# Two-layer gated network on one core: the norm ahead of the second layer's attention placed one slot earlier, and the last group stored in four blocks

## The chip, the core and the metric

The kernel runs on one core of a Trainium2 chip. The metric is the device time of one execution in microseconds. Its engines are TensorE (PE in the profile), VectorE (DVE), ScalarE (ACT), GpSimd (POOL) and SyncE (SP), which issues the DMAs of this part. Each works through its own list of instructions in order and waits on semaphores for the others.

## What is computed

Two layers act on `x` of 2 x 1024 tokens with 512 features. Each layer has an attention part and a feed-forward part, each behind a layer norm with a modulation, and each added back through a gate:

```python
h = _layernorm(x) * (1 + ca) + sa
x = x + ga * L0_attn(h)        # a gated delta-rule scan over time, 64 states
h = _layernorm(x) * (1 + cb) + sb
x = x + gb * L0_ffn(h)         # ternary weights, hidden 2048, silu(gate) * up, rms norm
h = _layernorm(x) * (1 + ca) + sa
x = x + ga * L1_attn(h)        # time mixing, k, v, r products, a wkv scan, output product
h = _layernorm(x) * (1 + cb) + sb
x = x + gb * L1_ffn(h)         # integer weights, hidden 1408, silu(gate) * up
```

## The kernel before

**Tiling.** The tokens are cut into four groups of 512 (`NG = 4`, `TG = 512`), each kept in SBUF as `xs[i]` with four blocks of 128 tokens (`NJ = 4`). The backbone of the kernel is the feed-forward work of both layers, cut into 108 tiles `t`: 16 hidden tiles for each group in the first layer (t = 0 to 63), then 11 for each group in the second (t = 64 to 107). For a tile, PE makes the gate half and the up half of the hidden values (`projected(t, 0)` and `projected(t, 1)`, L1482, eight 128x512 matmuls each, into the banks `pg[0]` and `pg[1]`) and, one tile later, the product back to features (`product(t - 1)`, L1496, eight matmuls into the four banks `pd`). ACT takes the tanh of the gate half (`gate_tanh`, L2064). DVE multiplies (`gate_product`, L1757, which frees `pg[0]`; `up_product`, L1764, which frees `pg[1]`) and, after ACT has made the high 16-bit half (`high_part`, L2071), subtracts for the low half (`low_part`, L1769), for which `product` waits.

**Slots.** Everything else is woven in between by hand. Each tile has three slots, q = 3t, 3t + 1 and 3t + 2, and each engine calls its `side(q)` in each of them. The order in time within a tile is

- PE: `projected(t, 0)`, `side(3t)`, `projected(t, 1)`, `side(3t + 1)`, `product(t - 1)`, `side(3t + 2)`;
- DVE: `gate_product(t)`, `side(3t)`, `up_product(t)`, `side(3t + 1)`, `low_part(t)`, then in tiles 17 to 38 one or two reductions over converted weights (`code_max`, L1728), then `side(3t + 2)`;
- POOL: `side(3t)`, `side(3t + 1)`, in the first layer the running sum of squares `squares(t)` (L2181), `side(3t + 2)`.

The first launch covers t = 0 to 16, then come a branch and the second launch with the rest, which begins at about 430 us of the profile.

**The norm of the second layer's attention.** It is made once for each group i, at slots counted from `ATT[i]` = 54, 110, 166 and 222 (tiles 18, 36, 55 and 74). With a = q - ATT[i], DVE runs two `norm_stats` (L1538) at a = -1 and two at a = 0, followed by `norm_sums` (L1544) and the variance (L1522). POOL takes the root at a = 0 (`root("y", i)`, L2164). DVE then writes the four rows of `xn` at a = 2 (`norm_rows`, L1550 and L1554) and sets the edge of the time shift (`edge`, L1779 to L1783). PE transposes `xn` at a = 4 to 7 (`feature_major`, L1304), one block of features in each slot. ACT brings them into `hm` at a = 4 to 7 and prepares the mixes at a = 5 to 10, DVE finishes the mixes at a = 6 to 11 (`mixes`, L1787), and from a = 10 on PE makes the k, v and r products (L1405) for four blocks of features, a block every 9 slots, and after them the output products (L1414) at a = 51 to 54. DVE adds these to `xs[i]` (`attended`, L1576 and L1534) at a = 52 to 55. As ATT rises by 56, this falls at a = -4 to -1 of the next group.

For the first norm, group 0 gets its last addition of the first layer from `residual` (L1597 and L1534) at the start of tile 17.

**The end.** After the last `product`, `residual(7, half)` scales blocks 0 and 1, adds them, then does so with blocks 2 and 3 (`tmp` has two buffers; L1594, L1534). `add_no` keeps the count of `added` after each half. SP waits for that count and stores the group's 1 MB in one DMA (`store_x`, L2224), then waits for `out_done`.

```python
for j in (2 * half, 2 * half + 1):
    gated(f, j)
for j in (2 * half, 2 * half + 1):
    dve.wait_ge(pd_free, f * NJ + j + 1)
    add_to(xs[f % NG], j)
add_no[f] = adds.n
```

Of the kernel before, what the change touches and what calls it, by code (L numbers as in the profile page):

```python
# [27 lines left out]
P = 128  # L28
# [3 lines left out]
TG = 512  # L32
NJ = TG // P
NG = B * S // TG
# [17 lines left out]
ORDER = (0, 2, 1, 3)  # L52
# [1059 lines left out]
def groups(nc, dram, keep, scan, shared, sems, ctx):  # L1112
    def sb(name, shape, dt=F32):
        return ctx.enter_context(nc.sbuf_tensor(name, shape, dt))
# [4 lines left out]
    def sem(name):  # L1119
        return ctx.enter_context(nc.semaphore(name))  # L1120
# [10 lines left out]
    xs = [sb(f"x{i}", [P, NJ, D]) for i in range(NG)]  # L1131
# [52 lines left out]
    codes_out, wi_in, wo_in, out_done = sem("codes_out"), sem("wi_in"), sem("wo_in"), sem("out_done")  # L1184
# [3 lines left out]
    d_done, pd_full, pd_free, added = sem("d_done"), sem("pd_full"), sem("pd_free"), sem("added")  # L1188
# [24 lines left out]
    ATT = [54 + 56 * i for i in range(NG)]  # L1213
# [64 lines left out]
    def bank(*key):  # L1278
        return po[use[key] % 2]
# [2 lines left out]
        return side_free[use[key] % 2]  # L1282


    root_no, var_no, add_no, code_no, roots = {}, {}, {}, {}, []
    c, adds = Count(None, steps), Count(None, added)

    norms = sorted([(PREP[f] or 0, ("x", f)) for f in range(2 * NG)] + [(ATT[i], ("y", i)) for i in range(NG)])
# [228 lines left out]
    def vector_program(dve, tiles):  # L1517
# [15 lines left out]
        def add_to(x, j):  # L1533
            adds.did(nc.vector.tensor_tensor(x[:, j], x[:, j], tmp[:, j % 2], ALU.add))  # L1534

        def norm_stats(i, j):
            adds.settle()
            c.did(nc.vector.bn_stats(stats[:, j], xs[i][:, j]))  # L1538
# [42 lines left out]
        def attention(i, j):  # L1581
            if j == 0:
                dve.wait_ge(x_in[i], 16)
            attended(i, j, 0, "a", i, j)
# [15 lines left out]
        def residual(f, half):  # L1600
            for j in (2 * half, 2 * half + 1):
                gated(f, j)
            for j in (2 * half, 2 * half + 1):
                dve.wait_ge(pd_free, f * NJ + j + 1)
                add_to(xs[f % NG], j)
            add_no[f] = adds.n

        def scan_evac(n, r):
# [37 lines left out]
        def scan_first(q):  # L1646
            if scan_step(q):
                n, r = scan_step(q)
                if r < R:
                    scan_evac(n, r)  # L1650
                else:
                    states(n)
# [208 lines left out]
        def side(q):  # L1861
            for f in range(1, NG):
                j = q - PREP[f] - 7
                if 0 <= j < NJ:
                    attention(f, j)
                    norm_stats(f, j)
            scan_first(q)
            if q:
                scan_second(q - 1)
            n, stage = section_part(q)  # L1870
            if EARLY_SECTIONS <= n < len(SECTIONS) and stage == 1:
                section(n)
            down_steps(q)
            if q in (SETTLED_AT, SETTLED_AT + 2):
                settled((q - SETTLED_AT) // 2)
            for f in range(1, 2 * NG):
                s = q - PREP[f]
                if f < NG:
                    if s == 0:
                        y_squares(f)  # L1880
                    if s == 2:
                        y_rows(f)
                    if s == 11:
                        norm_sums(("x", f))
                    s -= 10
                elif 0 <= s < 2:
                    norm_stats(f % NG, 2 * s)
                    norm_stats(f % NG, 2 * s + 1)
                    if s == 1:
                        norm_sums(("x", f))  # L1890
                if s == 3:
                    norm_rows(("x", f))
            if q == BOUND:
                second_bounds()
            if q == BOUND + 1:
                second_gates()
            if q in SUMS:
                i = SUMS.index(q)
                wait_full(dve, "sums", i)
                root_of(("sums", i), bank("sums", i)[:, 0:NJ], 1.0 / H0, fac[:, 2:3])  # L1900
            for i in range(NG):
                a = q - ATT[i]
                if -1 <= a < 1:
                    norm_stats(i, 2 * (a + 1))
                    norm_stats(i, 2 * (a + 1) + 1)
                    if a == 0:
                        norm_sums(("y", i))
                if a == 2:
                    norm_rows(("y", i))
                    edge(i)  # L1910
                if a == 8:
                    save_edge(i)
                for w, k in MIXES[a - 6] if 6 <= a < 6 + len(MIXES) else ():
                    mixes(i, w, k)
                for m in range(KD + 1):
                    p = a - FIRST - PERIOD * m
                    if m < KD:
                        if p == 0:
                            maxima(i, m)
                        if p == 3:  # L1920
                            numerators(i, m)
                        if p == 4:
                            denominators(i, m)
                        if p in (5, 6, 7):
                            outputs(i, m, p - 5)
                    if m and p in (1, 2):
                        outputs(i, m - 1, p + 2)
                if 0 <= a - FIRST - PERIOD * KD - 5 < NJ:
                    j = a - FIRST - PERIOD * KD - 5
                    attended(i, j, 2, "o", i, j)  # L1930
# [7 lines left out]
        for t in tiles:  # L1938
            f = place(t)[3]
# [215 lines left out]
    def pool_program(pool, tiles):  # L2155
        def root(*key):
            n = root_no[key]
            assert n == len(roots), key
            roots.append(key)
            if key[0] == "sums":  # L2160
                wait_freed(pool, *key)
            else:
                pool.wait_ge(var_ready, var_no[key])
            nc.gpsimd.tensor_tensor(rstd[:, n], var[:, n], power[:], ALU.pow).then_inc(rstd_ready, 1)  # L2164

        def parts(f, k):
            pool.wait_ge(h_ready, f * KD + k + 1)
            wait_freed(pool, ("x", f), k)
            nc.gpsimd.tensor_tensor(h16[f % 2][:, 1, k], hf[:, k % 2], h16[f % 2][:, 0, k], ALU.subtract  # L2169
                                    ).then_inc(hl_ready, 1)  # L2170

        def squares(t):
            _, _, m, f = place(t)
            pool.wait_ge(sq_ready, t + 1)
            if m == 1:
                if f:
                    wait_full(pool, "sums", f - 1)
                nc.gpsimd.tensor_tensor(acc[:], sqh[:, 0], sqh[:, 1], ALU.add).then_inc(acc_ready, 1)
            else:
                pool.wait_ge(acc_ready, f * ADDS + m - 1)  # L2180
                nc.gpsimd.tensor_tensor(acc[:], acc[:], sqh[:, m % 2], ALU.add).then_inc(acc_ready, 1)  # L2181

        def side(q):
            for f in range(1, 2 * NG):
                s = q - PREP[f]
                if f < NG:
                    if s == 0:
                        root("yT", f)
                    if s == 11:
                        root("x", f)  # L2190
                    s -= 10
                elif s == 1:
                    root("x", f)
                if 7 <= s < 7 + KD:
                    parts(f, s - 7)
            if q in SUMS:
                root("sums", SUMS.index(q))
            for i in range(NG):
                if q == ATT[i]:
                    root("y", i)  # L2200

        if tiles.start == 0:
            nc.gpsimd.memset(power[:], -0.5).then_inc(pool_steps, 1)
            pool.wait_ge(pool_steps, 1)
            root("yT", 0)
            root("x", 0)
            for k in range(KD):
                parts(0, k)
        for t in tiles:
            side(3 * t)  # L2210
            side(3 * t + 1)
            if t < NG * M0 and 1 <= t % M0 < M0 - 1:
                squares(t)
            side(3 * t + 2)

    def sync_program(sp, tiles):
        def load_x(i):
            g = ORDER[i]
            sp.dma_start(xs[i][:], dram["x"][g * TG:(g + 1) * TG, :].rearrange("(j p) d -> p j d", p=P)).then_inc(x_in[i], 16)

        def store_x(i):
            g = ORDER[i]
            sp.wait_ge(added, add_no[NG + i])
            sp.dma_start(dram["out"][g * TG:(g + 1) * TG, :].rearrange("(j p) d -> p j d", p=P), xs[i][:]  # L2224
                         ).then_inc(out_done, 16)
# [111 lines left out]
                if t == first_tile(NG + i + 1) + 2:  # L2337
                    store_x(i)
        if tiles.stop == TILES:
            store_x(NG - 1)  # L2340
            sp.wait_ge(out_done, NG * 16)

    def launch(tiles):
        with nc.Block() as block:
# [142 lines left out]
```

## Time and profile before

| what | value |
|---|---|
| median of 3 runs | 1219.66 us (1217.63 to 1222.06) |
| the profiled execution's own time | 1222.45 us |
| its span in the profile | 1220.30 us |
| PE busy | 1099.1 us, 90% of the span |
| DVE busy | 872.3 us, 71% |
| ACT busy | 527.3 us, 43% |
| POOL busy | 169.7 us, 14% |
| mean granted clock of PE | 0.925 of full speed |

Times in the profile are microseconds from the start of the span. A row of the timeline is a run of like instructions of one engine: the start, the time that it took, the engine, the line, what was written from what, and how many. In brackets stands the time for which the engine stood idle ahead of it and what released it. A run's length takes in the tail of its last instruction, so the next run may start a little before the sum of the two numbers. The profiled execution's own time is 2.15 us more than its span.

### The profile page before, as it was taken

The page shows a single profiled execution, that of the slowest core. Times are in us where ns is not written, and L with a number is a line of the kernel's source. Part 1 is how long each engine was busy: PE and PEld are TensorE (multiplying, and loading weights), DVE is VectorE, ACT ScalarE, POOL GpSimd, SP SyncE. Part 2 cuts the span into 40 slices and gives each one's busy share as a digit, 9 for nine tenths or more (in the row PEclk, how much of TensorE's full clock was granted, in tenths as well). Part 3 has the DMA queues.
Part 4 walks back from the last instruction along what each step waited for, and adds up shares of the span by engine and source line. Part 5 has one row for each costly group of instructions (what it writes and reads, how often), then busy time and mean ns, then how long its engine had stood idle before and what let it go on. Part 6 is the DMA issues. An engine that isn't in the chain of part 4 may idle for free. (4 is left out here: it accounts for less than half of the span.)

```text
span 1220.3 us, 13140 instructions
## 1 busy us (share of the span) xinstructions
PE 1099.1 (90%) x4432; PEld 543.0 (45%) x4432; DVE 872.3 (71%) x1602; ACT 527.3 (43%) x1102; POOL 169.7 (14%) x143
## 2 busy tenths in 40 slices
PE   7888778669998989998899899999998999999997
PEld 6546633444453434343344344444444444444443
DVE  4787764546675778877868799668898587785654
ACT  3555643235542546436326354244535163431421
POOL 3100000011110322112121131212302000200100
PEclk9756878559998999989999999999999999999999
DMA  8410110403230043213212002113020011020000
GB/s 261 174 56 35 53 35 18 173 4 108 80 121 1 18 141 97 89 58 114 76 53 70 18 27 64 40 35 100 26 68 18 1 53 35 18 70 1 1 35 35
DMA packets 47523, 75.55 MB, mean 62 GB/s; under 512 B 8320, under 2 KB 16000, under 8 KB 47328
## 3 DMA queue, kind: packets, MB, share of 16 engines
q1 hardware_dynamic: 47168, 74.62, 19.0%
q8 instruction: 36, 0.59, 0.2%
q0 software_dynamic: 288, 0.09, 0.2%
q14 instruction: 31, 0.25, 0.1%
HBM read 66.16 MB, written 8.54 MB: 61 GB/s over the span
## 5 line engine op out<-in xcount | busy, mean ns | idle before, releaser
L1482 PE MATMUL g_g<-h,wt 128*128 128x512 f16 x1728 | 400.5, 380 | 7.2 <-DVE hid L1764 3.5
L1482 PEld LDWEIGHTS g_g<-h,wt 128*128 128x128 bf16 (+1 forms) x1728 | 167.1, 98 | 225.1 <-issue 32.4
L1496 PE MATMUL g_d<-wt,parts 128*128 128x512 bf16 (+1 forms) x864 | 206.6, 382 | 5.5 <-DVE tmp L1597 2.7
L2071 ACT ACTIVATE parts<-hid 128x512 f16<-128x512 f32 x108 | 68.0, 629 | 306.7 <-DVE hid L1764 306.7
L1405 PE MATMUL g_o<-shared 128*128 128x512 f32 x384 | 180.3, 613 | 13.6 <-DVE tmp L1576 5.6
L1757 DVE SCALAR_TENSOR_TENSOR hid<-th,g_g 128x512 f32<-128x512 f32 x108 | 73.6, 681 | 137.9 <-ACT th L2064 137.7
L1496 PEld LDWEIGHTS g_d<-wt,parts 128*128 128x128 f16 x864 | 83.5, 99 | 114.9 <-issue 15.2
L2181 POOL TENSOR_TENSOR acc<-acc,sqh 128x512 f32<-128x512 f32 x52 | 77.4, 1488 | 305.8 <-ACT sqh L2077 305.8
L1405 PEld LDWEIGHTS g_o<-shared 128*128 128x128 f32 x384 | 74.0, 196 | 96.2 <-issue 71.1
L1769 DVE TENSOR_TENSOR parts<-hid,parts 128x512 f16<-128x512 f32 x108 | 89.3, 827 | 26.7 <-ACT parts L2071 26.5
L2164 POOL TENSOR_TENSOR g_rstd<-g_var,g_power 128x4 f32<-128x4 f32 x20 | 24.2, 1210 | 341.2 <-DVE g_var L1522 341.2
L1764 DVE SCALAR_TENSOR_TENSOR hid<-hid,fac,g_g 128x512 f32<-128x512 f32 x64 | 46.8, 732 | 23.4 <-PE g_g L1482 22.8
L2064 ACT ACTIVATE th<-g_g 128x512 f32<-128x512 f32 x64 | 37.7, 588 | 54.0 <-PE g_g L1482 54.0
L1414 PE MATMUL g_o<-shared 128*128 128x512 f32 x128 | 57.8, 595 | 2.3 <-DVE shared L1841 2.3
L2064 ACT ACTIVATE th<-g_g,sgate 128x512 f32<-128x512 f32 x44 | 30.1, 684 | 60.8 <-PE g_g L1482 60.8
L1832 DVE RECIPROCAL shared<-shared 128x256 f32<-128x256 f32 x32 | 55.8, 1744 | 0.0
L2169 POOL TENSOR_TENSOR h<-hf,h 128x512 f16<-128x512 f32 x32 | 42.3, 1322 | 82.9 <-ACT hf L1974 82.4
L1304 PE MATMUL g_o<-ident,xn 128*128 128x128 f32 x192 | 30.9, 288 | 15.7 <-DVE xn L1554 10.4
L2084 ACT ACTIVATE shared<-g_o 128x512 f32<-128x512 f32 x32 | 19.0, 592 | 60.0 <-PE g_o L1405 59.9
L1534 DVE TENSOR_TENSOR x<-x,tmp 128x512 f32<-128x512 f32 x64 | 42.7, 689 | 1.1
L1764 DVE SCALAR_TENSOR_TENSOR hid<-hid,sgu,g_g 128x512 f32<-128x512 f32 x44 | 32.0, 727 | 15.9 <-PE g_g L1482 15.4
L2077 ACT ACTIVATE sqh<-hid 128x512 f32<-128x512 f32 x64 | 39.3, 614 | 0.4 <-PE g_o L1394 0.3
(315 smaller groups left out, 1564.5 us busy)
## 6 DMA issues: line engine op xcount, KB each, us to landing
shared<-in_w SPq DMA_DIRECT2D x48, 256.0 KB, 2.7
x<-in_codes SPq DMA_DIRECT2D x32, 264.0 KB, 3.1
w_raw<-in_wt SPq DMA_DIRECT2D x16, 512.0 KB, 3.7
x<-in_wmod SPq DMA_DIRECT2D x7, 1024.0 KB, 5.2
wmod<-in_wmod SPq DMA_DIRECT2D x5, 1024.0 KB, 10.1
codes_f<-x SPq DMA_DIRECT2D x32, 132.0 KB, 1.7
gates<-in_x SPq DMA_DIRECT2D x4, 1024.0 KB, 8.0
x<-in_x SPq DMA_DIRECT2D x4, 1024.0 KB, 6.0
```

Of the source, the lines that this page charges most:

```text
L1405: mm = nc.tensor.matmul(dst[:], w1[:, n % 4, k], xmix[:, w, k], start=(k == 0), stop=(k == KD - 1))
L1414: mm = nc.tensor.matmul(dst[:], rw[:, k, j * P:(j + 1) * P], wo[:, k, :], start=(k == 0), stop=(k == KD - 1))
L1482: mm = nc.tensor.matmul(pg[i][:], wide[:, k, o:o + P], h16[f % 2][:, s, k], start=(s == 0 and k == 0), stop=(s == 1 and k == KD - 1))
L1496: mm = nc.tensor.matmul(pd[j][:], parts16[:, t % 3, s, j * P:(j + 1) * P], wd[:, m, :], start=(m == 0 and s == 0), stop=(done and s == 1))
L1534: adds.did(nc.vector.tensor_tensor(x[:, j], x[:, j], tmp[:, j % 2], ALU.add))
L1757: nc.vector.scalar_tensor_tensor(hid[:, t % 2], th[:], 1.0, pg[0][:], ALU.add, ALU.mult).then_inc(gate_free, 1)
L1764: nc.vector.scalar_tensor_tensor(hid[:, t % 2], hid[:, t % 2], const, pg[1][:], ALU.mult, ALU.mult).then_inc(up_free, 1)
L1769: nc.vector.tensor_tensor(parts16[:, t % 3, 1], hid[:, t % 2], parts16[:, t % 3, 0], ALU.subtract).then_inc(lo_ready, 1)
L1832: c.did(nc.vector.reciprocal(part, part))
L2064: nc.scalar.activation(th[:], pg[0][:], ACT.Tanh, scale=scale).then_inc(th_ready, 1)
L2071: nc.scalar.activation(parts16[:, t % 3, 0], hid[:, t % 2], ACT.Copy).then_inc(hi_ready, 1)
L2181: nc.gpsimd.tensor_tensor(acc[:], acc[:], sqh[:, m % 2], ALU.add).then_inc(acc_ready, 1)
```

## The change

Two things are changed. The first puts the norm ahead of the second layer's attention one slot (a third of a tile) earlier on DVE and POOL, for all four groups: statistics at a = -2 and -1, sums and root at a = -1, rows and edge at a = 1. The slots of PE and of ACT stay as they are, and so does the saving of the edge at a = 8. The second stores the last group by blocks of 128 tokens, each behind the count of `added` at its own addition, in four DMAs of 256 KB instead of one of 1 MB. The other three groups are stored as before.

```diff
@@ -1282,7 +1282,7 @@
         return side_free[use[key] % 2]
 
 
-    root_no, var_no, add_no, code_no, roots = {}, {}, {}, {}, []
+    root_no, var_no, add_no, block_no, code_no, roots = {}, {}, {}, {}, {}, []
     c, adds = Count(None, steps), Count(None, added)
 
     norms = sorted([(PREP[f] or 0, ("x", f)) for f in range(2 * NG)] + [(ATT[i], ("y", i)) for i in range(NG)])
@@ -1603,6 +1603,7 @@
             for j in (2 * half, 2 * half + 1):
                 dve.wait_ge(pd_free, f * NJ + j + 1)
                 add_to(xs[f % NG], j)
+                block_no[f, j] = adds.n
             add_no[f] = adds.n
 
         def scan_evac(n, r):
@@ -1900,12 +1901,12 @@
                 root_of(("sums", i), bank("sums", i)[:, 0:NJ], 1.0 / H0, fac[:, 2:3])
             for i in range(NG):
                 a = q - ATT[i]
-                if -1 <= a < 1:
-                    norm_stats(i, 2 * (a + 1))
-                    norm_stats(i, 2 * (a + 1) + 1)
-                    if a == 0:
+                if -2 <= a < 0:
+                    norm_stats(i, 2 * (a + 2))
+                    norm_stats(i, 2 * (a + 2) + 1)
+                    if a == -1:
                         norm_sums(("y", i))
-                if a == 2:
+                if a == 1:
                     norm_rows(("y", i))
                     edge(i)
                 if a == 8:
@@ -2196,7 +2197,7 @@
             if q in SUMS:
                 root("sums", SUMS.index(q))
             for i in range(NG):
-                if q == ATT[i]:
+                if q == ATT[i] - 1:
                     root("y", i)
 
         if tiles.start == 0:
@@ -2217,6 +2218,11 @@
         def load_x(i):
             g = ORDER[i]
             sp.dma_start(xs[i][:], dram["x"][g * TG:(g + 1) * TG, :].rearrange("(j p) d -> p j d", p=P)).then_inc(x_in[i], 16)
+
+        def store_block(i, j):
+            g = ORDER[i]
+            sp.wait_ge(added, block_no[NG + i, j])
+            sp.dma_start(dram["out"][g * TG + j * P:g * TG + (j + 1) * P, :], xs[i][:, j]).then_inc(out_done, 16)
 
         def store_x(i):
             g = ORDER[i]
@@ -2337,8 +2343,9 @@
                 if t == first_tile(NG + i + 1) + 2:
                     store_x(i)
         if tiles.stop == TILES:
-            store_x(NG - 1)
-            sp.wait_ge(out_done, NG * 16)
+            for j in range(NJ):
+                store_block(NG - 1, j)
+            sp.wait_ge(out_done, (NG - 1 + NJ) * 16)
 
     def launch(tiles):
         with nc.Block() as block:
```

## Rows read from the trace of the kernel before

**Rows 1.** Windows, second launch: us; PE, PEld, DVE, ACT, POOL busy; PEclk; DMA share; GB/s.

```profile
431.00:1210.00 779.00, 739.49 (x2941) 337.18 (x2940) 589.30 (x898) 325.96 (x551) 113.11 (x81) 0.99 0.16 51
```

**Rows 2.** Timeline of PE: start, us, what, idle before and its releaser.

```profile
440.73 1.90 PE L1482 MATMUL g_g<-h,wt 128*128 128x512 f16 x8 [0.31 <-DVE hid L1757]
...
443.20 1.90 PE L1482 MATMUL g_g<-h,wt 128*128 128x512 f16 x8 [0.58 <-DVE hid L1764]
...
447.79 0.63 PE L1304 MATMUL g_o<-ident,xn 128*128 128x128 f32 x4 [2.69 <-DVE xn L1554]
...
463.23 1.13 PE L1405 MATMUL g_o<-shared 128*128 128x512 f32 x2 [0.54 <-DVE shared L1787]
...
631.24 1.90 PE L1482 MATMUL g_g<-h,wt 128*128 128x512 f16 x8 [0.80 <-DVE hid L1757]
...
635.16 0.63 PE L1304 MATMUL g_o<-ident,xn 128*128 128x128 f32 x4 [2.02 <-DVE xn L1554]
...
805.71 1.90 PE L1496 MATMUL g_d<-wt,parts 128*128 128x512 bf16 x8 [0.21 <-DVE parts L1769]
...
809.88 0.63 PE L1304 MATMUL g_o<-ident,xn 128*128 128x128 f32 x4 [2.28 <-DVE xn L1554]
...
976.46 0.63 PE L1304 MATMUL g_o<-ident,xn 128*128 128x128 f32 x4 [0.59 <-DVE xn L1554]
...
992.54 1.13 PE L1405 MATMUL g_o<-shared 128*128 128x512 f32 x2 [1.21 <-DVE shared L1787]
```

**Rows 3.** Timeline of DVE around the first of the four norms.

```profile
437.13 0.69 DVE L1769 TENSOR_TENSOR parts<-hid,parts 128x512 f16<-128x512 f32 x1 [0.69 <-ACT parts L2071]
...
440.00 0.67 DVE L1757 SCALAR_TENSOR_TENSOR hid<-th,g_g 128x512 f32<-128x512 f32 x1
...
440.59 1.28 DVE L1538 BATCH_NORM_STATS2 g_stats<-x 128x6 f32<-128x512 f32 x2
...
442.40 0.75 DVE L1764 SCALAR_TENSOR_TENSOR hid<-hid,fac,g_g 128x512 f32<-128x512 f32 x1
...
445.73 1.92 DVE L1554 TENSOR_SCALAR xn<-x,g_rstd,g_nmr 128x512 f32<-128x512 f32 x4
```

**Rows 4.** Timeline of DVE around the second norm.

```profile
623.57 0.75 DVE L1764 SCALAR_TENSOR_TENSOR hid<-hid,fac,g_g 128x512 f32<-128x512 f32 x1 [2.52 <-PE g_g L1482]
...
630.50 0.68 DVE L1757 SCALAR_TENSOR_TENSOR hid<-th,g_g 128x512 f32<-128x512 f32 x1
...
632.15 2.87 DVE L1554 TENSOR_SCALAR xn<-x,g_rstd,g_nmr 128x512 f32<-128x512 f32 x4
```

**Rows 5.** The page, costliest groups: busy, mean ns; the roots on POOL.

```profile
L2164 POOL TENSOR_TENSOR g_rstd<-g_var,g_power 128x4 f32<-128x4 f32 x20 | 24.2, 1210 | 341.2 <-DVE g_var L1522 341.2
```

**Rows 6.** Timeline of DVE around the third norm.

```profile
799.26 0.69 DVE L1757 SCALAR_TENSOR_TENSOR hid<-th,g_g 128x512 f32<-128x512 f32 x1 [6.10 <-ACT th L2064]
...
806.56 1.23 DVE L1550 SCALAR_TENSOR_TENSOR g_nmr<-g_mv,g_rstd 128x4 f32<-128x4 f32 x1 [0.31 <-POOL g_rstd L2164]
...
807.82 1.91 DVE L1554 TENSOR_SCALAR xn<-x,g_rstd,g_nmr 128x512 f32<-128x512 f32 x4
```

**Rows 7.** Timeline of POOL at the third norm.

```profile
806.51 1.25 POOL L2181 TENSOR_TENSOR acc<-acc,sqh 128x512 f32<-128x512 f32 x1
```

**Rows 8.** Timeline of PE: the same eight matmuls behind two long waits.

```profile
520.20 6.37 PE L1405 MATMUL g_o<-shared 128*128 128x512 f32 x8 [3.02 <-DVE tmp L1576]
...
926.37 3.70 PE L1405 MATMUL g_o<-shared 128*128 128x512 f32 x8 [3.16 <-ACT hf L1974]
```

**Rows 9.** Timeline of the end, DVE and SP.

```profile
1214.26 1.28 DVE L1534 TENSOR_TENSOR x<-x,tmp 128x512 f32<-128x512 f32 x2
...
1215.57 0.37 SPq L2224 DMA_DIRECT2D out<-x  x1
```

**Rows 10.** DMA issues: count, KB each, median us from issue to landing.

```profile
shared<-in_w SPq DMA_DIRECT2D x48, 256.0 KB, 2.7
...
out<-x SPq DMA_DIRECT2D x4, 1024.0 KB, 4.4
```

## The prediction

> **What bounds the kernel now.** I read the windows first. In the 779 us from the second launch to the last product PE is busy for 739.5 us and its clock is granted at 0.99, that is 2.4 GHz for nearly all of it [rows 1]. So PE is the bound there, and what can be won is its idle time, some 40 us. The timeline of PE says where it lies and who ends it. Ahead of the four norms that the change moves, PE waits for `xn` for 2.69, 2.02, 2.28 and 0.59 us (at 447.79, 635.16, 809.88 and 976.46), and in the same few microseconds 0.31, 0.58, 0.80 and 0.21 us for a gate product, an up product or a low part that stood behind the norm on DVE [rows 2]. That is 7.58 and 1.90 us, 9.48 together: the pool from which the first part of the change draws. The end of the timeline gives the second: the last addition starts its pair at 1214.26, the store is issued at 1215.57 and the span ends at 1220.30, so 4.73 us go to the store alone [rows 9].
>
> **The norm, first group.** DVE's order is what changes; no instruction is added. Before, it idles 0.69 us ahead of the low part of tile 17 [rows 3] (and a little again ahead of the code reduction). The first pair of statistics (1.2 us by the step from one start to the next) moves in there, the second pair with the sums (442.40 less 440.59, 1.81 us) goes ahead of the gate product of tile 18. From the start of that idle time at 436.4 (437.13 less 0.69): statistics to 437.6, low part to 438.2, reduction to 438.9, second pair and sums to 440.7. The gate product ends at 441.3 instead of 440.6, the up product at 442.0 instead of 443.1, and the rows, 0.2 and 1.9 us, at 444.1 instead of 447.7 [rows 3]. The first half of tile 19 on PE thus waits 1.0 instead of 0.31, its second half waits no more, and with 1.73 us for each half (eight matmuls at full clock) PE is at the transposes at 444.9, where `xn` has been ready for 0.8 us. They started at 447.79: 2.9 us gained. Now something else is late: the low part, gate and up product of tiles 18 and 19 queue behind the rows, and DVE's chain is ahead by only some 1.7 to 2.5 us. PE's next wait, 0.54 us for a mix [rows 2], hands that back in part. I take 2.4 us.
>
> **Second group.** The pair of statistics that moves to a = -2 falls into an idle 2.52 us on DVE [rows 4] and costs nothing; without that cover it would cost its 1.2. The gate product of tile 37 ends near 629.9 instead of 631.1, so PE's first half of tile 38 starts at 630.44 (631.24 less its wait of 0.80). The rows now stand ahead of the up product and end at 632.0; PE is at the transposes at 632.17 and doesn't wait. The up product ends at 632.7, which costs PE's second half 0.1 us. That is 2.8 to 2.9; DVE's chain gains 2.4 here and little waits for it. I take 2.6. The rows before took 2.87 us instead of the 1.92 of the first group.
>
> **Third group.** Here the statistics fall into an idle 6.10 us [rows 6]. From the gate product at 799.26: 0.6 for it, 1.4 for `attended`, 1.2 for the second pair and 0.5 for the sums lead to 803.0, the up product ends at 803.7, ACT's high part at 804.3 and the low part at 805.0. The root, 1.2 us on average [rows 5], is there by 804.7 even at 1.4. What follows is the uncertain step. Before, the small product ahead of the rows took 1.23 us instead of 0.16, from 806.56 to 807.79, while POOL ran a sum of squares from 806.51 to 807.76 [rows 6, 7]: DVE stood until POOL was done. In the new order DVE comes to this product at 805.1 and meets the same sum: ACT's square, 0.6 us behind the high part, starts it near 804.9, and it ends near 806.2. So I let the rows end at 808.1. Without the stop it would be 807.1. PE, which loses its 0.21 ahead of `product(55)`, is there at 807.2: it gains 809.88 less 808.15, 1.7 us, and 0.1 less through the gate product behind the rows. I take 1.6, with 2.5 as the other end. The Trainium skill, in "SBUF — State Buffer", on contention at the shared port, says that a DVE instruction with two SBUF inputs and a GpSimd instruction that reads SBUF take a shared pair of ports in turn, and whoever comes second is held for the whole instruction. The trace agrees, with the 1.23 us. By it the stop comes wherever POOL starts first, as I have it; by instruction lengths alone the total would be 0.9 us lower.
>
> **Fourth group.** The wait of 0.59 us goes. Behind it DVE's chain is some 1.1 us ahead into the wait of 1.21 us for a mix [rows 2], so up to 0.5 more. I take 1.0.
>
> **Other edits.** `edge` moves along: three small memsets or one copy, and it waits for `rw_ready` of the group before, done eight slots earlier. POOL has one root of 1.2 us [rows 5] per group to do a slot earlier; at the second and the third group it stays ahead of or passes the sum of squares of its tile, which has a tile's time. SP gets nothing new there: its loads are released by PE, ACT and DVE and shift along with them. In the other direction lie the long DVE-bound stretches, which hand PE waits such as the 3.02 at 520.20 [rows 8]. DVE enters each of them after an idle moment that ended with PE's gate half, so they too begin earlier, and I let the gain through.
>
> **The store.** Blocks 0 and 1 are added one pair of scalings and one of additions (2.6 us) before blocks 2 and 3, and the last addition ends at 1215.54 as before [rows 9]. SP is free, each issue costs it under 0.4 us. What stands at the end is one DMA of 256 KB instead of 1 MB. The trace has no such store; the nearest row is a load of 256 KB in the same shape, 2.7 us from issue to landing, against 4.4 for the store of 1 MB [rows 10]: 1.7 us gained. Bounds: 0, if the last block waits for the bytes of the others, and 2.5. The Trainium skill, "DMA: Bandwidth & Descriptors", rules for kernel authors, speaks against the edit: it wants a megabyte or more in each DMA for bandwidth. Its fit of a fixed 2.0 us and the bytes at 436 GB/s, given for another issue path, makes an estimate of 2.6 us for 256 KB and 4.4 for 1 MB, so by the same page the edit wins 1.8; the trace's rows agree.
>
> **Sum.** 2.4 + 2.6 + 1.6 + 1.0 + 1.7 = 9.3 us off the profiled execution's 1222.45 us, which gives 1213.15. That execution stands 2.79 us above the median of the runs, so for the median 1219.66 - 9.3 = 1210.4 us, 0.76% less. About 0.3%, 3.7 us, is what a measurement of this kernel can tell from no change.
>
> **Rivals.**
> - *The gain is absorbed.* PE gains at the transposes but DVE, whose amount of work is the same, gives waits of the same length later, above all at the DVE-bound stretches of the first and second group. For it: DVE is busy 589 of 779 us, much more in places. Against: the idle moments of DVE ahead of those stretches. Left are the third and fourth group halved and the store, 1.3 + 1.7 = 3.0: 1216.7.
> - *The clock.* Behind a wait of 3.02 us the same eight matmuls took 6.37 us instead of 3.70, the lower of the two levels (1.2 GHz); behind one of 3.16 us at 926 they kept 2.4 GHz [rows 8]. The trace has three such falls, this one the dearest at 2.67 us. None lies at the four norms, so there is none to win there, but the shift can end or add one elsewhere. The Trainium skill, "TensorE: Matmul & The Clock Gate", wants no idle gaps over about 3 us between bursts; these two rows show it kept by one and not by the other. With one fall fewer 1207.7, one more 1213.1. This widens the forecast rather than replacing it.
> - *The blocks queue.* Each store waits out the one before it: the first issued at about 1212.4, four times 2.7, the end at 1223.2 in place of 1220.3. Then the store loses 2.9 instead of winning 1.7: 1215.0. Against: a DMA is issued without waiting for the last, and the blocks are 0.6 to 2 us apart at their additions anyway.
> - *The rows block the backbone; slower.* The moved rows stand ahead of a gate product, an up product or a low part in all four places. If POOL's root or sum of squares comes so late that the rows end after PE's old start (447.8, 635.2, 809.9, 976.5), nothing is won and PE loses a run of rows, 1.92 us, in each place: 7.7 - 1.7 = 6.0 us more, 1225.7. It decides from a delay of the rows of 3.1 us in the second and 1.8 us in the third place; the root takes 1.2 [rows 5] and one sum 1.25 [rows 7], so it would need both in a row at the wrong moment.
> - *The norm is not what PE waits for.* If `xn` is on time and another wait (a bank, ACT's part) ends last, the outcome is the one of the absorbed gain.
>
> **How the numbers follow.** The forecast with its clock cases has 0.72 (6 to 14 us gained), the absorbed gain 0.14, the queued blocks 0.07, the blocked backbone 0.03, other small outcomes 0.04. The lower end takes all 9.48 us of waits, 0.5 behind them, 2.0 for the store and one fall of the clock less, 14.7: 1205.0. The upper end is near the absorbed gain, 1216.5. Faster by over 0.3%: the forecast, the queued blocks and most of the rest, but only a part of the absorbed gain, 0.87; within 0.3%: 0.10; slower: 0.03.
>
> **What would show it.** In the changed profile, PE's waits for `xn` at the four norms should be under 0.2 us in three places and near 0.9 in the third, with the wait for the gate product at the first group near 1.0. The product `g_nmr` or the first of the rows in the third group should show the stop of about a microsecond beside POOL's sum. Three stores of 256 KB should be issued before the last, and the span should end 2.7 to 3.1 us after the last issue. The prediction is wrong if `xn` still releases PE at these places, if the starts of PE's work ahead of 640 and of 830 have not come forward by 2 and 6 us, or if the last store takes over 4 us.

## The result and the profile after

The changed kernel took 1214.70 us in the median of 10 runs (1211.52 to 1220.20), the kernel before 1222.15 in 10 runs (1217.63 to 1225.17). The ratio is 0.9951, with an interval of 0.9933 to 0.9969: 6.0 us less, between 3.8 and 8.2. That is faster by more than the 0.3% that can be told from no change, and less than the 9.3 us of the forecast, which lie outside the interval. The median itself is inside the forecast's 1205.0 to 1216.5 us, though the kernel before stands 2.5 us above the 1219.66 that the forecast started from. The profiled execution took 1214.66 us with a span of 1212.60.

| us | before | after |
|---|---|---|
| span | 1220.30 | 1212.60 |
| start of the second launch on PE | 429.86 | 427.93 |
| from there to the last product | 779.95 | 776.40 |
| from the last product to the end | 10.49 | 8.27 |

I leave the 1.93 us at the start out: no instruction of the first launch is moved, and the profiles below start the second launch anywhere between 422.5 and 431.5 us. Both profiles of the changed kernel start it at 427.9 and both of the kernel before at 429.9 to 430.1, though, so whether the medians hold a part of this isn't shown. What the change did is 3.55 us in the long stretch and 2.22 at the end. So I count from the start of the second launch from here on. In this stretch PE is busy for 741.9 us, its clock granted at 0.99 as in [rows 1].

The timeline of PE after, at the places of [rows 2] and [rows 8]:

```profile
439.42 0.82 PE L1482 MATMUL g_g<-h,wt 128*128 128x512 f16 x3 [0.93 <-DVE hid L1758]
...
443.34 0.63 PE L1304 MATMUL g_o<-ident,xn 128*128 128x128 f32 x4 [0.29 <-DVE xn L1554]
...
448.87 0.66 PE L1304 MATMUL g_o<-ident,xn 128*128 128x128 f32 x4 [0.92 <-ACT shared L1982]
...
459.98 1.12 PE L1405 MATMUL g_o<-shared 128*128 128x512 f32 x2 [0.53 <-DVE shared L1788]
...
627.79 0.63 PE L1304 MATMUL g_o<-ident,xn 128*128 128x128 f32 x4 [0.26 <-DVE xn L1554]
...
635.21 0.66 PE L1304 MATMUL g_o<-ident,xn 128*128 128x128 f32 x4 [0.59 <-ACT shared L1982]
...
641.72 1.16 PE L1322 MATMUL g_o<-ident,bmax 128*128 128x128 f32 x8 [0.67 <-DVE bmax L1734]
...
803.65 0.63 PE L1304 MATMUL g_o<-ident,xn 128*128 128x128 f32 x4 [0.96 <-DVE xn L1554]
...
920.26 5.09 PE L1405 MATMUL g_o<-shared 128*128 128x512 f32 x8 [3.17 <-ACT hf L1975]
```

The waits for `xn` are 0.29, 0.26, 0.96 and none, where they were 2.69, 2.02, 2.28 and 0.59. The gate product of the first group is waited for 0.93 us, forecast 1.0. But in the first two groups a new wait stands further on among the transposes, 0.92 and 0.59 us, and its releaser is ACT: in the first group the third block needs the PSUM bank that ACT empties of the first, in the second group the fourth block that of the second. And the last row shows the eight matmuls behind the wait of 3.17 us at 5.09 us, where they took 3.70 [rows 8].

DVE around the first group, with POOL beside it. The last row is the up product of tile 19:

```profile
440.32 2.87 DVE L1554 TENSOR_SCALAR xn<-x,g_rstd,g_nmr 128x512 f32<-128x512 f32 x4
...
445.15 0.75 DVE L1765 SCALAR_TENSOR_TENSOR hid<-hid,fac,g_g 128x512 f32<-128x512 f32 x1
```

The same up product in the kernel before:

```profile
448.39 0.75 DVE L1764 SCALAR_TENSOR_TENSOR hid<-hid,fac,g_g 128x512 f32<-128x512 f32 x1
```

And the sum of squares on POOL beside the moved rows:

```profile
441.47 1.44 POOL L2182 TENSOR_TENSOR acc<-acc,sqh 128x512 f32<-128x512 f32 x1 [1.60 <-ACT sqh L2078]
```

Here the four rows took 2.87 us instead of the 1.92 of [rows 3], while POOL's sum of squares ran. In the third group it is the small product ahead of the rows, as forecast:

```profile
800.30 1.25 DVE L1550 SCALAR_TENSOR_TENSOR g_nmr<-g_mv,g_rstd 128x4 f32<-128x4 f32 x1
```

```profile
800.26 1.27 POOL L2182 TENSOR_TENSOR acc<-acc,sqh 128x512 f32<-128x512 f32 x1 [0.83 <-ACT sqh L2078]
```

The end, in the timeline of SP from 1209.5 us on and in the DMA issues, against [rows 9] and [rows 10]:

```profile
1209.48 0.93 SPq L2225 DMA_DIRECT2D out<-x  x2
```

```profile
out<-x SPq DMA_DIRECT2D x4, 256.0 KB, 2.1
```

The first of the four is issued at 1206.88 and the last takes the final 0.33 us of that row, from 1210.08 to 1210.41. From it to the end of the span are 2.5 us, where one store of 1 MB took 4.7.

**A ledger at equal clock.** PE's clock falls to 1.2 GHz for some microseconds behind some of its waits, and not at the same waits in each execution. So each group is read between two places that have no such difference between them, or it is taken off. First group: the mix is waited for until 33.37 us (from the start of the second launch) before and 32.05 after, 1.3 us gained. Third: from the end of a wait for a gate product to the end of one for an up product it was 73.0 us in the kernel before,

```profile
771.77 3.63 PE L1482 MATMUL g_g<-h,wt 128*128 128x512 f16 x16 [0.30 <-DVE hid L1757]
...
844.78 1.90 PE L1482 MATMUL g_g<-h,wt 128*128 128x512 f16 x8 [0.21 <-DVE hid L1764]
```

and it is 71.8 in the changed one, 1.2 gained (the third row here ends the fourth group's piece):

```profile
766.89 3.63 PE L1482 MATMUL g_g<-h,wt 128*128 128x512 f16 x16 [0.31 <-DVE hid L1758]
...
838.66 1.68 PE L1482 MATMUL g_g<-h,wt 128*128 128x512 f16 x7 [0.21 <-DVE hid L1765]
...
987.06 1.12 PE L1405 MATMUL g_o<-shared 128*128 128x512 f32 x2 [1.21 <-DVE shared L1788]
```

Fourth: from 926.37 to 992.54 it was 66.2; after, 66.8 from 920.26 to 987.06, with 1.6 us of clock lost (granted 0.60 over the 4 us from 919.93), so 65.2: 1.0. The second group, from the last wait well ahead of the transposes (172.79 before, 170.09 after) to the transposes of the bound `bmax` (217.93 and 213.79, L1322), comes out at 1.4. Together 4.9 us, with the store 7.1.

The stretch itself is 3.55 us shorter, so 1.4 of the 4.9 went to the clock. Most of that is one swap. In the kernel before the clock held behind the wait of 2.58 us at 251 and fell behind that of 1.44 at 258; in the changed kernel it fell behind the 2.58 (at 247) and held behind the 1.44. This and the fall of 1.6 us at 492 cost 2.8 us, and two earlier falls are 1.4 us shorter.

### The profile page after: what moved, and what is told of

It is laid out like the page before. It is cut to its first block and busy times, and to the rows that moved or that the text cites. A ratio compares the mean times of both kernels' runs of the same rounds, so it can differ in the third digit from the quotient of the medians.

```text
span 1212.6 us, 13096 instructions
## 1 busy us (share of the span) xinstructions
PE 1094.7 (90%) x4385; PEld 542.4 (45%) x4432; DVE 872.2 (72%) x1602; ACT 527.2 (43%) x1102; POOL 170.1 (14%) x143
## 5 line engine op out<-in xcount | busy, mean ns | idle before, releaser
L1496 PE MATMUL g_d<-wt,parts 128*128 128x512 bf16 (+1 forms) x831 | 200.2, 381 | 7.6 <-DVE tmp L1597 2.7
L1405 PE MATMUL g_o<-shared 128*128 128x512 f32 x384 | 181.1, 615 | 13.6 <-DVE tmp L1576 5.6
L1405 PEld LDWEIGHTS g_o<-shared 128*128 128x128 f32 x384 | 74.4, 198 | 96.5 <-issue 71.5
L2078 ACT ACTIVATE sqh<-hid 128x512 f32<-128x512 f32 x64 | 39.3, 614 | 0.4 <-PE g_o L1394 0.3
```

Source lines behind the costliest of these rows:

```text
L1405: mm = nc.tensor.matmul(dst[:], w1[:, n % 4, k], xmix[:, w, k], start=(k == 0), stop=(k == KD - 1))
L1496: mm = nc.tensor.matmul(pd[j][:], parts16[:, t % 3, s, j * P:(j + 1) * P], wd[:, m, :], start=(m == 0 and s == 0), stop=(done and s == 1))
```

## The experiments

Medians and ratios are against runs of the kernel before on the same chip. The waits are summed over PE's rows from the second launch to the last product. "Lost clock" is the sum over windows of 4 us of (1 - granted clock) x 4 us, windows of 0.97 and above left out. Not all of it costs time: 1.7 us of the changed kernel's 10.1 were lost at 160 us, where PE would otherwise have waited for DVE.

| kernel | ratio (interval) | stretch | waits | lost clock | last product to end |
|---|---|---|---|---|---|
| before | 1 | 779.95 | 39.3 | 6.8 | 10.49 |
| changed | 0.9951 (0.9933 to 0.9969) | 776.40 | 32.9 | 10.1 | 8.27 |
| e1, norm only | 0.9950 (0.9927 to 0.9973) | 776.35 | 32.7 | 10.1 | 10.42 |
| e2, store only | 0.9983 (0.9961 to 1.0005) | 779.88 | 39.2 | 6.8 | 8.27 |
| e3, ACT's slot first | 0.9931 (0.9906 to 0.9956) | 776.36 | 33.0 | 10.1 | 8.20 |
| e4, the same in before | 1.0007 (0.9987 to 1.0027) | 785.19 | 39.2 | 11.9 | 10.43 |
| e5, POOL's sum waits | 0.9925 (0.9901 to 0.9949) | 774.82 | 32.4 | 8.6 | 8.23 |
| e6, two halves | one run | 778.97 | 34.2 | 10.1 | 8.98 |
| e7, changed again | one run | 779.79 | 32.7 | 13.5 | 8.26 |
| e8, before again | one run | 779.80 | 38.7 | 6.8 | 10.45 |
| e9, e3 and e5 | 0.9940 (0.9918 to 0.9963) | 775.21 | 32.8 | 8.4 | 8.28 |
| e10, first group only | one run | 778.92 | 36.2 | 8.5 | 8.21 |
| e11, third group only | one run | 780.28 | 37.8 | 8.6 | 8.27 |

**The two parts apart.** e1 is the changed kernel with the old store, e2 has the four blocks and the old slots.

```diff
 # e1
-            for j in range(NJ):
-                store_block(NG - 1, j)
+            store_x(NG - 1)
 # e2
-                if -2 <= a < 0:
+                if -1 <= a < 1:
...
-                if q == ATT[i] - 1:
+                if q == ATT[i]:
```

> Only the norm is moved; the last group is stored in one transfer as before. Theory (the two parts add, the store gives 2.2 us and the norm the rest): the end from the last store's issue stays 4.7 us, the stretch from the second launch to the last product shrinks by 3 to 5 us against the kernel before (779.95 there), and the median is 3 to 5 us lower. Rival (the norm's part is given back almost whole, the measured gain is the store's): the stretch shrinks by under 1.5 us and the median moves by under 1.5 us.

> Only the last group's store is cut into four blocks; the norm is where it was. Theory: 2.2 us off (span end less last issue 2.5 instead of 4.7 us), the stretch from the second launch to the last product unchanged within the clock's scatter of some 2 us. Rival (the store is worth more or less in the median than in the one profile): over 3.5 us or under 1 us off.

In the traces the parts add to 0.1 us: e1 has the stretch of the changed kernel and the end of the old one, e2 the other way round. The store is worth 2.2 us. In the medians the norm alone shows 6.1 us (3.3 to 8.9), more than the 3 to 5 expected, and the store 2.1 (-0.6 to 4.8); medians of this kernel are too coarse to split 6 us.

**What takes back the gain at the transposes.** e3 moves the weight conversions behind ACT's slot 3t + 1 in the two tiles where the new waits stand, so ACT empties the first bank sooner. e4 does that to the kernel before.

```diff
             high_part(t)
+            if t in (19, 38):
+                side(3 * t + 1)
             for p in code_parts(t):
                 code(p)
-            side(3 * t + 1)
+            if t not in (19, 38):
+                side(3 * t + 1)
             side(3 * t + 2)
```

> The changed kernel, and ScalarE takes its slot 3t+1 ahead of the weight conversions in tiles 19 and 38 only, so the first (and in tile 38 the second) transposed block is brought out of its PSUM bank about 1.1 us sooner. Theory (PE's new waits of 0.92 and 0.59 us at the third and fourth block of transposes are a bank that ScalarE frees late, behind the conversions): both waits go, the first two groups gain together 1.0 to 1.5 us more, and the median is 1 to 1.5 us below the changed kernel. Rival (DVE's chain behind the moved rows is the limit): the waits go but PE's next waits for a mix (0.53 us) and for the bound (0.67 us) grow by as much, and the median doesn't move.

> The kernel before with the same ScalarE edit in tiles 19 and 38. It had no wait at the third or fourth block of transposes. Theory: nothing gained, median within 1 us of before, waits for xn of 2.7 and 2.0 us unchanged. Rival (the conversions hold back something else too): over 1 us faster or slower.

My theory fell. Both bank waits went, and these rows of PE in e3 show where they went to:

```profile
463.59 1.12 PE L1405 MATMUL g_o<-shared 128*128 128x512 f32 x2 [1.60 <-DVE shared L1788]
```

```profile
645.32 1.16 PE L1322 MATMUL g_o<-ident,bmax 128*128 128x128 f32 x8 [1.48 <-DVE bmax L1734]
```

The mix is waited for 1.60 instead of 0.53 us and the bound 1.48 instead of 0.67, and both start at the same 32.1 and 213.8 us as in the changed kernel. The stretch is 776.36 against 776.40. So the bank is only the first place where PE stands; what sets its next start is the chain behind the moved rows, as the rival had it. The chain begins at DVE's up product and runs on over ACT: in the changed kernel ACT starts the high part at 18.01 us and works without a gap until its tanh at 22.06, for which DVE's next gate product waits 1.65 us. In e3 ACT does the same work in another order, and the tanh stands at 22.06 again. That ACT's share of the chain can't be shortened is not shown; no run takes work off it there. That the median of e3 lies 2.4 us below the changed kernel's by the ratios has no counterpart in its trace. e4 changed no wait at the norms, as expected; its stretch of 785.19 is the clock's (below).

**The stop by POOL.** e5 keeps POOL's sum of squares back in three tiles until the rows are written.

```diff
                 pool.wait_ge(acc_ready, f * ADDS + m - 1)
+                if t in (18, 36, 55):
+                    n = norm_no["y", (18, 36, 55).index(t)]
+                    pool.wait_ge(xn_ready, n * NJ + NJ)
```

> The changed kernel, and GpSimd starts its sum of squares in tiles 18, 36 and 55 only once the rows of xn are written, so it can't hold up VectorE there. Nothing is left out. Theory (in the first group VectorE's chain is 1 us later than forecast because GpSimd's sum stops one of the rows, 2.87 instead of 1.92 us, and in the third group the small product, 1.25 instead of 0.16): the rows take 1.92 and the product 0.16 us, PE's waits for xn of 0.29 and 0.96 us go, the mix of the first group comes 0.9 us sooner, and the waits before the last product sum to 31 instead of 32.9 us; the stretch is about 2 us shorter at equal clock falls. Rival (the long rows are a trait of the instruction's place, not of GpSimd): durations and waits as in the changed kernel.

DVE in e5, first and third group. POOL's sum starts at 437.33 in the first, behind the rows:

```profile
435.24 1.92 DVE L1554 TENSOR_SCALAR xn<-x,g_rstd,g_nmr 128x512 f32<-128x512 f32 x4
```

```profile
794.42 0.16 DVE L1550 SCALAR_TENSOR_TENSOR g_nmr<-g_mv,g_rstd 128x4 f32<-128x4 f32 x1
```

The rows take 1.92 us and the product 0.16: the stop was POOL's. PE has no wait for `xn` left at any of the four norms, and the mix comes at 31.1 instead of 32.1 us. The sum of the waits fell by 0.5 only, not by 1.9: 1.5 of waits for `xn` and 0.4 at the bank are gone, and waits of 1.10 and 0.42 us more near 162 and 169 are back, which a slow clock had covered in the changed kernel. In pieces without a difference of the clock, e5 gains 1.0 us at the mix, 0.3 in the second group (from the wait at 169.3 to the bound 43.45 us, where the changed kernel takes 43.70) and 1.1 in the third, between the same two waits as in the ledger:

```profile
761.00 3.63 PE L1482 MATMUL g_g<-h,wt 128*128 128x512 f16 x16 [0.31 <-DVE hid L1758]
...
831.69 1.90 PE L1482 MATMUL g_g<-h,wt 128*128 128x512 f16 x8 [0.21 <-DVE hid L1765]
```

That is 70.7 us instead of 71.8, and 73.0 in the kernel before; e9 has 70.7 too. So POOL's stops cost 2.3 us, near the 2 expected at equal clock. The stretch is only 1.6 us shorter, because the clock fell at other waits: e5 loses less of it in sum (8.6 against 10.1 us), but 0.7 us more of what it loses counts, as 1.7 of the changed kernel's cost nothing. e5 is the fastest of the kernels by the ratio (0.9925), though its interval overlaps that of the change. e9 puts both edits together.

> The edits of e5 (GpSimd's sum waits for the rows) and of e3 (ScalarE's slot ahead of the conversions in tiles 19 and 38) together. Theory (what comes behind the transposes is set by VectorE's chain, the bank only hides part of it): the bank waits of 0.54 and 0.59 us go and the waits for the mix and the bound grow by as much, the waits sum to 32.4 us as in e5, no faster than e5. Rival (with the stop of VectorE gone, the bank is the limit): the sum falls to 31.5 us or less and the product of tile 108 comes 1 us sooner at equal clock.

The bank waits are gone, the waits for the mix and the bound are 1.31 and 1.49, and the stretch is 775.21 against 774.82. No gain, so here too the bank is not what sets PE's next start.

**One group at a time.** `d` is 1 for the group named and 0 for the rest.

```diff
-                if -2 <= a < 0:
-                    norm_stats(i, 2 * (a + 2))
...
-                if a == 1:
+                d = 1 if i in (0,) else 0      # (2,) in e11
+                if -1 - d <= a < 1 - d:
+                    norm_stats(i, 2 * (a + 1 + d))
...
+                if a == 2 - d:
```

> Only the first group's norm is moved, the store is in four blocks. Theory (the first group is worth 1.3 us where 2.4 were forecast, because the rows are stopped 1 us by GpSimd and VectorE's chain sets the next mix): PE's mix at 32.1 instead of 33.4 us from the start of the second launch, wait for xn 0.29; the waits of the other three groups 2.02, 2.28 and 0.59 as in the kernel before, and the stretch some 1.3 us shorter at equal clock falls. Rival (PE gets the whole 2.5 us that it wins at the transposes): the mix at 31 us.

> Only the third group's norm is moved, the store is in four blocks. Theory: waits for xn 2.69 and 2.02 as before, 0.96 in the third group, and from the third group's start to the next long stretch 1.3 to 1.5 us gained (from 341.9 to 414.9 us, 73.0 before, 71.7 or a little less now). Rival (the gate product behind the rows costs PE what the waits gain): 72.5 or more. For PE's clock: the changed order had a fall behind the wait of 3.16 us near 492 in each of its profiles; theory that it hangs on when that wait comes and not on the order: it can be there or not in this one and in e10.

e10 has the mix at 32.0 us: 1.3 from the first group. It also shares all falls of the clock with the changed kernel up to the second group, so the two can be set side by side there: PE is at the second group's transposes at 202.6 in e10 and at 199.9 in the changed kernel, 2.7 us sooner, but at the bound at 215.2 and 213.8, 1.4 sooner. e11 has 71.8 us from 341.9 to 413.7, where it was 73.0. And it is slower over the whole stretch than the kernel before, by 0.3 us, since the clock fell behind the wait of 3.16 us.

**The clock.** e7 and e8 are the two kernels unchanged.

> The changed kernel once more, for PE's clock alone. Theory (which waits end in a fall of the clock differs from execution to execution, and with it the stretch, while the waits themselves repeat): the waits sum to 32.9 us again within 0.3, and the clock falls in other places or for other lengths than the 10.1 us of lost clock in the first profile. Rival (the falls belong to this order of work): the same places and 10.1 us again.

> The kernel before once more, for PE's clock alone. Theory: waits of 39.2 us again, the clock lost differs from the first profile's 6.8 us. Rival: the same places and 6.8 us, so the changed order costs some 3 us of clock each time.

The changed kernel has the same waits as in its first profile, each to 0.02 us, and 3.4 us between the stretches of its two executions. This is the instruction group of [rows 8] in e7, behind the same wait; in e8 it took 3.70 us again, in e11 5.31:

```profile
920.28 6.78 PE L1405 MATMUL g_o<-shared 128*128 128x512 f32 x8 [3.17 <-ACT hf L1975]
```

At 2.4 GHz it takes 3.70 us, and 6.78 when the granted clock is 0.50 all through. e7 has a further fall behind the wait of 1.89 us that ends at 617.7, which none of the others has.

e8 lost 6.8 us again, which is the number that its rival named, but not at the same places: one of its falls stands at 18 us, behind the wait for `xn` of the first norm, where the first profile has none. e4 lost 11.9 in the old order. Over whole executions the granted clock averages 0.924 in the ten runs of the changed kernel and 0.925 to 0.926 in the sets of runs of the kernel before. That is 0.2 to 1.8 us more lost by the changed kernel, so that it pays some 3 us each time is not borne out. e4, with the waits of the kernel before, fell at four more windows and took 5.2 us more. Within the stretch, the falls are the larger part of what one execution of a kernel differs from another by. Part of it goes with the order: where this wait begins near 493.3 us (the kernel before, e2, e8) the clock held in three of three; in the nine executions that come to it sooner, and in e4 which comes later, it fell. What decides is left open: it isn't the wait's length, which is 3.15 to 3.17 in all of them.

**Two halves.**

```diff
-            for j in range(NJ):
-                store_block(NG - 1, j)
-            sp.wait_ge(out_done, (NG - 1 + NJ) * 16)
+            for h in range(2):
+                store_half(NG - 1, h)
+            sp.wait_ge(out_done, (NG - 1 + 2) * 16)
```

> The changed kernel with the last group stored in two transfers of 512 KB, each behind its second addition. Theory (the end is a fixed part of about 1.4 us from issue to the end and the bytes at some 380 GB/s): from the last issue to the span's end 3.2 us, between 2.5 (256 KB last) and 4.7 (1 MB), so 0.7 us later than four blocks. Rival (the four blocks win because the early ones are gone, the size of the last matters little): 2.6 us or less.

```profile
1207.38 0.37 SPq L2225 DMA_DIRECT2D out<-x  x1
```

The second half is issued at 1207.38 and the span ends at 1210.6: 3.2 us, 0.7 more than with four blocks. With 2.5, 3.2 and 4.7 us for 256 KB, 512 KB and 1 MB the time is about 1.8 us and the bytes at some 360 GB/s. With four, two and one transfers the issue of the last one comes at the same addition, so the size of the last transfer is what counts.

## Why the prediction was right in sign and high in size

- **The signs that it named.** The stop at the third norm (0.96 us, forecast 0.9) and the wait for the gate product (0.93, forecast 1.0) came, three stores were issued ahead of the last, and that one took at most 2.5 us. Three signs failed: `xn` still releases PE after 0.29 and 0.26 us at the first and second norm, where under 0.2 were forecast; PE's starts ahead of 830 came forward by 4.3 us and not 6 (the transposes at 809.88, from the common start; the 6.2 by the profile's own times is luck, with 1.9 of the start in it); and the span ends 2.5 us after the last issue, not 2.7 to 3.1.
- **What bounds.** PE's waits ahead of the four norms were the right pool. Of 9.48 us there, 1.5 for `xn` and 1.1 for products and low parts are left (the 0.93 and 0.16 among them). The mechanism works as forecast: 2.5 us gained at the first transposes (17.93 to 15.41), 2.7 at the second (e10 against the change), 1.4 at the third (38.11 us before, 36.76 after, from the wait at 771.77 or 766.89 to the transposes), forecast 2.9, 2.8 and 1.7.
- **First group, 2.4 forecast, 1.3 measured.** The step that failed is "DVE's chain is ahead by only some 1.7 to 2.5 us", of which I took nearly all. The up product of tile 19 came 18.53 us after the start and comes 17.22 now, 1.3 sooner, and that is what PE's next mix got. I had charged the stop by POOL to the third group and left it out of the first: there POOL's sum of tile 18 hits the rows themselves, 2.87 us. e5 gives the 1.0 back: without the stop the first group gains 2.3 us (33.37 less 31.09), so the stop left out is nearly the whole of this miss. The condition was in the forecast's own rows, since the sum starts when ACT's square is done, and that moves forward with the up product.
- **Second group, 2.6 forecast, 1.4 measured.** The step was "DVE's chain gains 2.4 here and little waits for it". The rows moved from behind the up product to ahead of it. So ACT's high part, the low part, the reduction and the next gate product all start from an up product that is later than its neighbours, and the chain gained 1.4: counted from the wait at 172.79 or 170.09, the up product of tile 37 comes 0.9 us later than before and that of tile 38 1.4 us sooner. And something waits: the bank (0.59) and the bound (0.67). POOL's stop has 0.3 us of it (e5).
- **What waits next.** I named a mix. It is a bank first, which I had not seen, but e3 and e9 show that emptying it sooner by this edit gains nothing.
- **Third and fourth group, 1.6 and 1.0 forecast, 1.2 and 1.0 measured.** The stop of 1.25 us came as forecast, with 0.96 us of wait (0.9). Without it the third group gains 2.3 us (73.0 less 70.7 in e5), near the 2.5 that the forecast had as its other end. The Trainium skill, "SBUF — State Buffer", on contention at the shared port: the trace agrees in both groups (1.25 instead of 0.16 us, 2.87 instead of 1.92), and e5 shows the stop gone when POOL starts second. The rows have one tensor input each and were held too. The page says so of such instructions where they run in a mode with two ports; whether these did, no row here shows.
- **The store, 1.7 forecast, 2.2 measured.** The row that I took, a load of 256 KB at 2.7 us, was too long: the stores landed in 2.1. The blocks did not queue. The Trainium skill, "DMA: Bandwidth & Descriptors", gives a fixed 2.0 us plus bytes at 436 GB/s, for another issue path. That makes estimates of 2.6, 3.2 and 4.4 us for the three sizes; the stores landed in 2.1, 2.8 (e6) and 4.4, so for these the measured times go before the page. To the span's end 1.8 us and 360 GB/s fit the three.
- **Sum.** 1.3 + 1.4 + 1.2 + 1.0 + 2.2 = 7.1 us at equal clock, inside the measured 3.8 to 8.2; 9.3 was not. The forecast kept the clock apart, as one fall more or fewer of 2.67 us. (That is the excess of one row; by the windows this fall lost 3.4 us, granted 0.62 and 0.53 over 8 us.) In the profile the clock fell in five places instead of three, at one of them for nothing, and 1.4 us of the 4.9 in the stretch went to it. The forecast also had no fall at the four norms, read from one trace: e8 and e4, with the waits of the kernel before, fell behind the waits for `xn` of 2.69 and 2.02 us.

The absorbed gain was the nearest rival and is partly true: of the 2.5, 2.7 and 1.4 us won at the first three transposes 1.3, 1.4 and 1.2 were left; 2.7 went to the chain behind the moved rows, at once and not in the long stretches further on. There the waits (3.01, 2.58 and 1.44 us) are as long as before. The first comes 1.3 us sooner, which is what was left by then; the others come 4.1 and 1.2 us sooner, the 2.7 left by then and what the falls of the clock gave and took.

## What to carry to other kernels

When work on a shared engine is moved ahead, the waiting engine gains at that place only what the chain behind the moved work also gains: take the start of the next instructions that the other engines live on (here the up product one tile on) and not the moved result. When two engines share a port, moving one moves the point where it meets the other, so look for the meeting anew at each place. And where single executions differ by several microseconds through falls of the clock, read a small change in the trace, in pieces counted from a common start, and let the medians only say whether it is there.

## What was not expected of the hardware

- The changed kernel took 776.40 and 779.79 us for the same stretch with the same waits, and the kernel before and e4, whose waits are the same too, 779.95 and 785.19.
- The clock also fell behind shorter waits, of 1.44 us (at 258 in the kernel before, where the eight matmuls of L1405 that come next took 5.40 instead of 3.70 us), 1.89 (e7) and 2.69 (e8), while the same waits kept 2.4 GHz in other executions.
- Thirteen executions have the wait of 3.15 to 3.17 us ahead of the same eight matmuls, and they took 3.70 us or between 5.09 and 6.78.
- A 256 KB store landed in 2.1 us in the median and a load of 256 KB in 2.7 [rows 10].
